# Graph attention with a mixture of experts: merged value products, and a gate computed from f16 halves

### What does this kernel compute?

```python
# x: (3327, 128) f32; adj: (3327, 3327) int32, 0/1, about 0.12% ones
def gnn(features, adj, Wq, Wk):
    Qn = cos_normalize(features @ Wq.T)
    Kn = cos_normalize(features @ Wk.T)
    att = softmax(where(adj > 0, Kn @ Qn.T, -9e15), axis=1)
    prop = att @ features
    has_edge = (sum(adj, axis=1) > 0)[:, None]
    prop = has_edge * prop + (1 - has_edge) * features
    return 0.5 * prop + 0.5 * features

def ffn(x, gate_w, gate_b, w1, w2, w3):       # 16 experts, hidden 256, top 2
    probs = softmax(x @ gate_w + gate_b)
    top_probs, top_idx = top_k(probs, 2)
    top_probs = top_probs / sum(top_probs)
    # each row goes through its two experts: (silu(x @ w1[e]) * (x @ w2[e])) @ w3[e],
    # weighted with top_probs and summed
    ...

x = x + gnn(layernorm(x), adj, Wq, Wk)
x = x + ffn(layernorm(x), gate_w, gate_b, w1, w2, w3)
```

### What does the change do?

Each value tile's p_hi is multiplied once with 257 columns (high half, column of ones, low half) in place of 129 and 128 columns; the two results lie side by side in o_ps, and the high and low sums are added after the evacuation, which now is two copies. The normalised rows f2 are split by VectorE into f16 halves, TensorE transposes four f16 tiles in place of two f32 ones, and the gate logits are three f16 products per half chunk in place of one f32 product. The ranks take three products, with a third block of zeros in one_hot_sum. Statistics, normalisation and transposes are placed about a step earlier, and GpSimd computes the reciprocal root ahead of both scatters.

```diff
-    LO = D + 2
+    LO = D + 1
...
-        o_sb = sb("o_sb", [P, 2, D + 1], F32)
+        o_sb = sb("o_sb", [P, 2, LO + D], F32)
...
         def mix_output(c, ns, ep, ready):
-            ep(ns.tensor_tensor(mix[:, :, :], o_sb[:, :, 0:D], small[:, 3, :].unsqueeze(2).to_broadcast(wide), ALU.mult))
+            ep(ns.tensor_tensor(mix[:, :, :], o_sb[:, :, 0:D], o_sb[:, :, LO:LO + D], ALU.add))
+            ready()
+            ep(ns.tensor_tensor(mix[:, :, :], mix[:, :, :], small[:, 3, :].unsqueeze(2).to_broadcast(wide), ALU.mult))
...
-                pool.wait_ge(weights_ready, c + 1)
-                mix_output(c, nc.gpsimd, ep)
+                def ready():
+                    pool.wait_ge(weights_ready, c + 1)
+
+                pool.wait_ge(o_evac, c * 2 + 2)
+                mix_output(c, nc.gpsimd, ep, ready)
                 assert k[0] == POOL_EP
-                if at_least(c, 1):
-                    scatter_rows(c - 1, 0)
                 pool.wait_ge(var2_ready, c + 1)
                 nc.gpsimd.tensor_tensor(small[:, 6, :], small[:, 5, :], neg_half[:, 0:2], ALU.pow).then_inc(rstd2_ready, 1)
                 if at_least(c, 1):
+                    scatter_rows(c - 1, 0)
                     scatter_rows(c - 1, 1)
...
-            pe.wait_ge(gate_in, 32)
+            pe.wait_ge(gate_lo_done, 1)
...
             def values(c, u):
-                if u == 0 and at_least(c, 1):
-                    pe.wait_ge(o_evac, c)
...
                 for a in range(2):
+                    if u == 0 and at_least(c, 1):
+                        pe.wait_ge(o_evac, c * 2 + a - 1)
...
-                        nc.tensor.matmul(o_ps[:, a, 0:D + 1], p_hi[:, b, at], f[:, 0:D + 1], start=first, stop=False)
-                        nc.tensor.matmul(o_ps[:, a, 0:D], p_hi[:, b, at], f[:, LO:LO + D], start=False, stop=False)
+                        nc.tensor.matmul(o_ps[:, a, 0:LO + D], p_hi[:, b, at], f[:, 0:LO + D], start=first, stop=False)
                         last = nc.tensor.matmul(o_ps[:, a, 0:D + 1], p_lo[:, b, at], f[:, 0:D + 1], start=False, stop=final)
...
             def transpose_f2(c):
-                pe.wait_ge(f2_ready, c + 1)
-                for a in range(2):
-                    last = nc.tensor.transpose(f2t_bank[:, a * P:(a + 1) * P], f2[:, a, :], id32[:, :])
+                pe.wait_ge(f2_lo_done, c + 1)
+                for h in range(2):
+                    for a in range(2):
+                        last = nc.tensor.transpose(f2t_bank[:, h, a, :], f2_half[:, h, a, :], id16[:, :])
...
             def gate_logits(c):
                 pe.wait_ge(f2t_done, c + 1)
                 for a in range(2):
-                    last = nc.tensor.matmul(logits_bank[:, a * E:(a + 1) * E], f2_t[:, a * P:(a + 1) * P], gate_sb[:, :],
-                                            start=True, stop=True)
+                    to = logits_bank[:, a * E:(a + 1) * E]
+                    nc.tensor.matmul(to, f2_t[:, 0, a, :], gate_hi[:, :], start=True, stop=False)
+                    nc.tensor.matmul(to, f2_t[:, 0, a, :], gate_lo[:, :], start=False, stop=False)
+                    last = nc.tensor.matmul(to, f2_t[:, 1, a, :], gate_hi[:, :], start=False, stop=True)
...
             def ranks(c):
-                oh = [one_hot_sum[:, a, :] for a in range(2)]
-                nc.tensor.matmul(r[:, 0:E], before16[:, :], oh[0], start=True, stop=True)
-                nc.tensor.matmul(r[:, E:2 * E], before16[:, :], oh[1], start=True, stop=False)
-                nc.tensor.matmul(r[:, E:2 * E], ones16[:, :], oh[0], start=False, stop=True)
-                nc.tensor.matmul(r[:, 2 * E:3 * E], ones16[:, :], oh[0], start=True, stop=False)
-                nc.tensor.matmul(r[:, 2 * E:3 * E], ones16[:, :], oh[1], start=False, stop=True).then_inc(rank_ps, 1)
+                first = one_hot_sum[:, 0:1, :].to_broadcast([P, 2, E])
+                nc.tensor.matmul(r[:, 0:3 * E], before16[:, :], one_hot_sum[:, :, :], start=True, stop=False)
+                nc.tensor.matmul(r[:, E:3 * E], ones16[:, :], first, start=False, stop=False)
+                nc.tensor.matmul(r[:, 2 * E:3 * E], ones16[:, :], one_hot_sum[:, 1, :], start=False, stop=True).then_inc(rank_ps, 1)
...
+                    if at_least(c, 1) and u == 8:
+                        transpose_f2(c - 1)
                     values(c, u)
...
-                        if u == 7:
-                            transpose_f2(c - 1)
...
             def evacuate(c):
                 act.wait_ge(pv_done, (c + 1) * G)
-                nc.scalar.copy(o_sb[:, :, :], o_ps[:, :, 0:D + 1]).then_inc(o_evac, 1)
+                for a in range(2):
+                    nc.scalar.copy(o_sb[:, a, :], o_ps[:, a, 0:LO + D]).then_inc(o_evac, 1)
...
+            def split_norm(c):
+
+                wait_alone(dve, f2_ready, c + 1)
+                nc.vector.tensor_copy(f2_half[:, 0, :, :], f2[:, :, :]).then_inc(f2_hi_done, 1)
+                wait_alone(dve, f2_hi_done, c + 1)
+                nc.vector.tensor_tensor(f2_half[:, 1, :, :], f2[:, :, :], f2_half[:, 0, :, :], ALU.subtract).then_inc(f2_lo_done, 1)
...
-                if at == (6, 0):
+                if at == (5, 0):
                     stats_begin(c)
-                if at == (6, 1):
+                if at == (5, 1):
                     stats_end(c)
-                if at == (8, 0):
+                if at == (7, 0):
                     epilogue_norm(c)
+                if at == (7, 1):
+                    split_norm(c)
...
             dve.wait_ge(gate_in, 32)
+            nc.vector.tensor_copy(gate_hi[:, :], gate_sb[:, :]).then_inc(gate_hi_done, 1)
+            dve.wait_ge(gate_hi_done, 1)
+            nc.vector.tensor_tensor(gate_lo[:, :], gate_sb[:, :], gate_hi[:, :], ALU.subtract).then_inc(gate_lo_done, 1)
...
                 if i == 2:
                     epilogue_norm(G - 1)
+                    split_norm(G - 1)
```

More of the change, by code:

```diff
@@ L139, in graph_attention_moe @@
         f2 = sb("f2", [P, 2, D], F32)
-        f2_t = sb("f2_t", [P, CH], F32)
+        f2_half = sb("f2_half", [P, 2, 2, D], F16)
+        f2_t = sb("f2_t", [P, 2, 2, P], F16)
+        gate_hi = sb("gate_hi", [P, E], F16)
+        gate_lo = sb("gate_lo", [P, E], F16)
         logits = sb("logits", [P, 2, E], F32)
@@ L144, in graph_attention_moe @@
         one_hot = sb("one_hot", [P, 4, E], F32)
-        one_hot_sum = sb("one_hot_sum", [P, 2, E], F16)
+        one_hot_sum = sb("one_hot_sum", [P, 3, E], F16)
         row_of = sb("row_of", [P, 2, E], F32)
@@ L187, in graph_attention_moe @@
         xt_bank = [misc[0][:, b * P:(b + 1) * P] for b in range(4)]
-        f2t_bank = misc[1][:, 0:CH]
+        f2t_bank = misc[1][:, 0:CH].bitcast(F16).rearrange("p (h a n) -> p h a n", h=2, a=2)
         slots_bank = misc[1][0:1, 512 - 2 * TABLE:512]
@@ L218, in graph_attention_moe @@
         f2_ready, gap_ready, one_hot_ready = sem("f2_ready"), sem("gap_ready"), sem("one_hot_ready")
+        f2_hi_done, f2_lo_done, gate_hi_done, gate_lo_done = sem("f2_hi_done"), sem("f2_lo_done"), sem("gate_hi_done"), sem("gate_lo_done")
         tails_ready, places_ready, place_steps = sem("tails_ready"), sem("places_ready"), sem("place_steps")
@@ L233, in graph_attention_moe @@
         sum_a, sum_done, out_stored = sem("sum_a"), sem("sum_done"), sem("out_stored")
-        POOL_EP = 3
+        POOL_EP = 4
         DVE_EP = 13
@@ L359, in _, with mix_output @@
             sp.wait_ge(out_stored, 16 * 7)
-        def mix_output(c, ns, ep):
+        def mix_output(c, ns, ep, ready):
             xc = x_sb[:, bass.ds(c * CH, CH)].rearrange("p (a d) -> p a d", a=2)
@@ L443, in _ @@
             step(nc.gpsimd.memset(pad_rows[:, :], 0.0))
+            step(nc.gpsimd.memset(one_hot_sum[:, 2, :], 0.0))
             step(nc.gpsimd.memset(pad_rows[:, D + 1:D + 2].bitcast(I32), NO_ROW))
@@ L767, in expert_out @@
                     if isinstance(i, int) and i == 3:
-                        pe.wait_ge(o_evac, G)
+                        pe.wait_ge(o_evac, 2 * G)
                     for k in range(H // P):
@@ L874, in evacuate @@
                 act.wait_ge(pv_done, (c + 1) * G)
-                nc.scalar.copy(o_sb[:, :, :], o_ps[:, :, 0:D + 1]).then_inc(o_evac, 1)
+                for a in range(2):
+                    nc.scalar.copy(o_sb[:, a, :], o_ps[:, a, 0:LO + D]).then_inc(o_evac, 1)
             def copy_f2t(c):
                 act.wait_ge(f2t_ps, c + 1)
-                nc.scalar.copy(f2_t[:, :], f2t_bank).then_inc(f2t_done, 1)
+                nc.scalar.copy(f2_t[:, :, :, :], f2t_bank).then_inc(f2t_done, 1)
             def exp_gate(c):
@@ L1076, in weights_begin @@
                 k[0] = 0
-                dve.wait_ge(o_evac, c + 1)
+                dve.wait_ge(o_evac, c * 2 + 2)
                 total = o_sb[:, :, D]
@@ L1132, in epilogue_one_hot @@
                 oh = one_hot[:, :, :].rearrange("p (a k) e -> p a k e", a=2)
```

(6 more changed lines are left out.)

### Where does the old version spend its time?

The page is one execution under the profiler, slowest core; times in us unless marked ns, Lnnn a source line. Parts: engine busy times, 40 slices in busy tenths (PEclk is TensorE's granted clock), DMA queues, the critical chain, the costliest instruction groups (busy, mean ns, idle before and its releaser), DMA issues.

```text
span 451.3 us, 15075 instructions
## 1 busy us (share of the span) xinstructions
PE 401.0 (89%) x4868; PEld 345.6 (77%) x4868; DVE 363.1 (80%) x1086; ACT 319.0 (71%) x809; POOL 263.6 (58%) x335
## 2 busy tenths in 40 slices
PE   0787899999999999999999999999789979999910
PEld 0464799999999999999999999999655646666600
DVE  4999987888879797979798888888888657777716
ACT  1776867686868677777777786868568858888810
POOL 4644812356657575747474747576557776666730
PEclk9999999999999999999999999999989999999975
DMA  8600478647474756556474756210133433233139
GB/s 223 244 0 3 162 273 320 207 151 213 166 251 143 249 166 207 186 186 205 167 237 153 239 189 187 111 54 31 28 99 103 134 105 111 82 81 89 38 127 327
DMA packets 40681, 70.48 MB, mean 156 GB/s; under 512 B 5274, under 2 KB 22815, under 8 KB 40644
## 3 DMA queue, kind: packets, MB, share of 16 engines
q1 hardware_dynamic: 34356, 55.07, 39.3%
q0 software_dynamic: 5568, 13.24, 8.1%
q10 hardware_dynamic: 720, 1.70, 1.0%
HBM read 60.29 MB, written 10.69 MB: 157 GB/s over the span
## 4 chain that ended last, share of the span: by engine, by line
PE 45%; DVE 22%; issue 14%; SPq 5%; ACT 4%; DMA 4%; POOL 3%; DVEq 1%; POOLq 0%; ACTq 0%
PE bank L627 5%; PE bank L622 5%; PE bank L623 5%; PE bank L624 5%; PE o_ps L657 5%; PE o_ps L656 5%; PE o_ps L658 5%; DVE p_lo L1042 4%; POOL expert_rows L548 3%; DVE mask L1035 2%; SPq L318 2%; DVE ss L1008 1%; PE bank L749 1%; ACT bank L871 1%; DVE row_pick L1161 1%
## 5 line engine op out<-in xcount | busy, mean ns | idle before, releaser
L1042 DVE TENSOR_TENSOR p_lo<-bank,p_hi 128x512 f16<-128x512 f32 x169 | 115.8, 686 | 31.5 <-ACT bank L871 30.4
L870 ACT ACTIVATE p_hi<-bank 128x512 f16<-128x512 f32 x169 | 101.1, 598 | 55.0 <-PE bank L627 53.8
L656 PE MATMUL o_ps<-f_aug,p_hi 128*128 128x129 f16 x676 | 123.6, 219 | 0.8 <-DVE p_lo L1042 0.8
L657 PE MATMUL o_ps<-f_aug,p_hi 128*128 128x128 f16 x676 | 123.6, 220 | 0.0
L658 PE MATMUL o_ps<-f_aug,p_lo 128*128 128x129 f16 x676 | 123.1, 218 | 0.0
L871 ACT ACTIVATE bank<-bank 128x512 f32<-128x512 f32 x169 | 100.8, 596 | 0.0
L622 PE MATMUL bank<-qk_hi 128*128 (+1 forms) x338 | 91.9, 272 | 2.7 <-DVE mask L1035 2.7
L627 PE MATMUL bank<-id,mask 128*128 128x128 f16 x676 | 92.9, 219 | 0.0
L624 PE MATMUL bank<-qk_hi,qk_lo 128*128 (+1 forms) x338 | 92.1, 272 | 0.0
L623 PE MATMUL bank<-qk_lo,qk_hi 128*128 (+1 forms) x338 | 92.0, 272 | 0.0
L548 POOL DMA_INDIRECT expert_rows<-adj_sb,y_idx x67 | 65.8, 983 | 25.6 <-issue 21.5
(11 more groups left out here) (175 smaller groups left out, 874.0 us busy)
## 6 DMA issues: line engine op xcount, KB each, us to landing
adj_sb<-in_adj_dram SPq DMA_DIRECT2D x24, 768.0 KB, 4.8
adj_sb<-in_adj_dram SPq DMA_DIRECT2D x12, 1024.0 KB
adj_sb<-in_adj_dram SPq DMA_DIRECT2D x12, 767.0 KB, 5.4
w_raw<-in_L_ffn_w_dram POOLq DMA_DIRECT2D x12, 512.0 KB, 6.0
adj_sb<-routed_rows SPq DMA_DIRECT2D x67, 65.0 KB, 1.9
out_dram<-x_sb SPq DMA_DIRECT2D x5, 320.0 KB, 4.2
qk_hi<-expert_rows SPq DMA_DIRECT2D x4, 320.0 KB, 7.2
qk_lo<-expert_rows ACTq DMA_DIRECT2D x4, 320.0 KB, 7.7
```

Of the source, the lines that this page charges most:

```text
L656: nc.tensor.matmul(o_ps[:, a, 0:D + 1], p_hi[:, b, at], f[:, 0:D + 1], start=first, stop=False)
L657: nc.tensor.matmul(o_ps[:, a, 0:D], p_hi[:, b, at], f[:, LO:LO + D], start=False, stop=False)
L870: nc.scalar.activation(p_hi[:, b, :], bank[b][:, :], ACT.Exp).then_inc(p_hi_done, 1)
L1042: nc.vector.tensor_tensor(p_lo[:, b, :], bank[b][:, :], p_hi[:, b, :], ALU.subtract).then_inc(p_lo_done, 1)
```

### What were the times without the change?

| what | value |
|---|---|
| median of 3 runs | 453.24 us (450.82 to 453.74) |
| profiled execution, its own time | 452.97 us |
| its span in the profile | 451.3 us |
| busy: TensorE matmul / VectorE / ScalarE / GpSimd | 401.0 / 363.1 / 319.0 / 263.6 us |
| granted TensorE clock, mean | 0.977 |
| chain that ended last, by engine | PE 45%, DVE 22%, issue 14%, SPq 5%, ACT 4%, DMA 4%, POOL 3% |

### Faster or slower?

The edit cost 0.85% of the run time.

The changed kernel takes 456.62 us (median of 4 runs, 456.06 to 457.0) against 453.34 us for the kernel before (four runs as well): a ratio of 1.0085, 95% interval 1.0052 to 1.0118. It is 3.3 us slower, where 8 us less were forecast. The profiled execution has a span of 455.2 us against 451.3 us.

What follows compares the result with a forecast made beforehand. It took TensorE to bound the attention stage (busy 268.41 of 273 us). Merge, routing savings and added costs summed to 453.2 - 3.5 - 6.5 + 2 = 445 us, range 440.5 to 450.5.

Steps and rivals of the forecast that it cites:

- What TensorE saves: Attention stage: merged product 15 to 28 ns a step, about 3.5 us; transposes, gate and ranks 0.55 us a chunk, 6.5 us.
- What VectorE bears: Attention stage: a copy and a subtraction per chunk plus waits, 10 us in all, against 31.4 us idle before low parts.
- What GpSimd's addition costs: Attention stage: GpSimd gets one more addition ahead of the statistics; no time was given for it.
- What the second evacuation costs: Attention stage: ScalarE gets a second evacuation; no time was given for it.
- The last chunk: Its additions stand in the expert stage and may cost 1 us; TensorE stalls behind fuller VectorE 1 us more.
- The strongest other way: VectorE and GpSimd's longer chain makes TensorE wait about 1 us per chunk at the transposes: 458 us; chance of slower 0.06.

### Why was the prediction wrong?

**The main cause.** The merged 257-column product leaves its two sums side by side, and bringing them together costs more than the product saves. Each chunk of rows has 13 steps, and in ten middle chunks TensorE now waits 0.83 us on average for VectorE's low part of step 5 (u = 5, counted from 0; "step 4-5" below is the distance from the first values product of step 4 to that of step 5). The low part, p_lo, is what VectorE computes of each step's exponentials before TensorE can take the step's values. Before the change the one of step 5 ended only 0.16 us ahead of the values that use it. In a middle chunk (the seventh) it now ends 0.67 us later, counted from the chunk's first values product, than in a kernel whose low sums are neither evacuated nor added: 0.45 us are a VectorE operation that GpSimd's addition holds up, 0.23 us are ScalarE's second evacuation. Without these two operations the kernel took 449.1 us in place of 456.6; that is 7.5 us for this tail (5.1 us the addition, 2.5 us the evacuation, by a kernel with the second evacuation alone at 451.6 us), against 1.8 us that the merge gained (450.9 us with separate products and the rest of the change).

**What TensorE saves: right.** The prediction gave 15 to 28 ns a step for the merge and 0.55 us a chunk for transposes, gate and ranks. The trace shows steps of 1.545 us in place of 1.56, so the low end of the first (2.6 us over 169 steps, where the sum had 3.5), and 0.36 + 0.27 + 0.06 = 0.69 us for the second. The distance of 128-column products was 0.056 us; the Trainium skill ("TensorE: Matmul & The Clock Gate", section "Wait — 56ns, not 53.3ns?") tells of a fixed cost of about 2.5 ns a product over its columns at the full clock. The trace agrees for the distance: 11 of them took 0.62 us, 56.4 ns each, for products of 128 or 129 columns. Dropping one product of three saved about 4 ns, somewhat more than that fixed cost.

**What VectorE bears: the step that failed.** The prediction set about 10 us of new VectorE work against 31.4 us of idle time and found room. The work was larger: VectorE's busy time grew by 16 us in the stretch from 62 to 335 us. The two halves of f2 take 8.5 us, the operation that the addition holds takes 4.5 us more, and the mask operations take 494 ns each on average in place of 435. Above all, idle time is a sum over thirteen steps, and it lay in others: in the same chunk 1.42 us of it stood ahead of one low part at the chunk's start. Between the low parts of steps 4 and 5 VectorE also had a mask and the ranks' work, and no idle time; the slack of TensorE there was at most 0.16 us. The work that reached this place was not the split of f2: with the split and the earlier statistics in place, but separate products and no tail, the kernel took 450.9 us, less than before. It should have been read step by step: when each low part ends and when its values begin.

**What GpSimd's addition costs: put at nothing.** The prediction named this addition of the high and low sums and gave it no price. It takes 0.62 us on GpSimd, and while it runs an operation of VectorE of two elements a partition takes 0.62 us in place of 0.17. Added alone to the kernel before, it took the time from 453.3 to 457.6 us. The kernel before already showed this: the first operation of the weights (128x2) took 1.08 us, and it ended 0.03 us after a GpSimd operation of 1.15 us that had begun 0.10 us ahead of it.

```profile
178.60 1.15 POOL L497 TENSOR_TENSOR rows<-f,rows 128x512 f16<-128x512 f32 x1 [3.92 <-ACT rows L888]
178.70 1.08 DVE L1079 TENSOR_SCALAR small<-o_sb 128x2 f32<-128x2 f32 x1
```

The Trainium skill says why ("SBUF — State Buffer", section "SBUF: two separate sides"): the two engines share a pair of ports, held as an exclusive lock for a whole instruction, which among VectorE's operations those in a two-port mode need, and those with two inputs in SBUF against a GpSimd operation that reads SBUF. The trace agrees: held operations end with GpSimd's, 0.03 us behind it, while the low parts, one of whose inputs is in PSUM, stay at 0.68 to 0.69 us beside GpSimd's work. Moved behind the weights, the addition lengthened the chain so that a later GpSimd operation held a four-element conversion (0.55 in place of 0.17 us); the kernel took 454.0 us.

**What the second evacuation costs: taken as free.** ScalarE had 70 us of idle time in the stretch, yet the second copy stands ahead of exponentials that VectorE waits for at the start of the chunk: the first low part behind it begins 1.07 us into the chunk in place of 0.84. With both copies but no addition the kernel took 451.6 us, 2.5 us more than with one.

**The last chunk.** One microsecond was put down for stalls and one for the expert stage. The last chunk grew by 1.45 us, up to its last values. In it VectorE also makes the schedule of the expert stage and is what TensorE waits for, so what is added to it counts: with separate products 0.83 us of growth remained, and the copy and the subtraction of f2 take 0.29 and 0.42 us there. The expert stage, where the prediction had placed the cost, did not grow: from the first to the last of ScalarE's 67 activations there (one per routed tile) both traces have 101.0 us.

**The strongest other way: half right.** The prediction's rival was a longer chain of VectorE and GpSimd that makes TensorE wait about 1 us in every chunk, ending at 458 us. The size was right (1.06 us) and the place wrong: not at the transposes, whose input now comes in time, but at a low part in front of them. That the size came out is luck: nothing in the rival led to this low part. With 6% the chance of a slower kernel was far too small beside it.

**What stays open.** Without the tail TensorE still waits 0.19 us at step 4-5 and 0.21 us at step 5-6. Of the first, 0.12 us is that TensorE itself gets there earlier (four steps are 0.015 us shorter and one is 0.06); why the low part ends 7.94 us into the chunk and not 7.77 was not taken apart. Of the second, about 0.1 us is the earlier statistics, which alone made this step 0.09 us longer on average in the kernel before; the rest is open. So is what makes the mask operations longer. One microsecond of the difference between the two profiled spans arises in the first 43 us, ahead of any changed operation; the medians, not the spans, carry the verdict.

### What carries over to other kernels?

Idle time of an engine is worth only what it is at the step where the next engine has the least slack: compare, step by step, when a product is ready and when it is used, before work is put on a "free" engine. Merging two products that add into one place saves only the gap between them if the columns stay, here 4 ns each, and whatever must join the two results afterwards has to be cheaper than that. Price an operation on GpSimd also by the VectorE operations that it holds up, however small they are.

### What did the runs show of the hardware?

- A GpSimd operation held some small VectorE operations until it ended: 0.62 in place of 0.17 us (scalar operation, 128x2) and 0.55 in place of 0.17 us (conversion, 128x4). Others it did not hold: a reciprocal of 128x2 took 0.15 us while a GpSimd operation of 0.63 us ran (184.11 in the changed kernel), and low parts, which read PSUM, kept their 0.68 us.
- Which of the two began first decides. In the kernel before, the ranks' product of two SBUF tiles (row_pick, 128x64) took 0.70 us at the step that mattered, where it began at 183.23 behind a GpSimd operation of 183.12, and 0.22 us in the last chunk, where it began at 310.82 ahead of one of 310.87. About half a microsecond of the ranks' work at step 4-5 was thus such a wait already.
- Sixteen-column f16 products follow each other every 0.025 us (six in 0.15 us), so six cost TensorE less than four f32 passes, for which step 9-10 was 0.27 us longer.
